# Two transformer blocks on eight cores: all four written-out instruction orders shifted in places, and one fill tied to VectorE's constants

## The chip, the cores and the metric

The kernel runs on all 8 cores of one Trainium2 chip, as one launch. Each core computes four of the 32 batches, with its own copy of all weights, and no core talks to another. The metric is the device time in microseconds of the slowest core; before the change it is 136.43 us, the median of 3 runs (136.42 to 136.44).

## The reference

x is (32, 128, 128), the context (32, 77, 128). Two blocks follow one another.

```python
# block 0: quantised attention, D = 128, H = 16 heads of 8
h1 = ln(x, ln1);  x = attn(h1, h1) + x          # self attention, 128 keys
h2 = ln(x, ln2);  x = attn(h2, context) + x     # 77 keys
h3 = ln(x, ln3);  a, g = split(h3 @ ff_w1 + ff_b1)
x = a * gelu(g) @ ff_w2 + ff_b2 + x
# attn: q, k, v are rounded to 8 bits by given steps; softmax of q.k * SCALE is rounded to
#       8 bits too; out = (that @ v) @ wo + bo
# block 1: the same without rounding
x = x + softmax(q(ln(x)) . k(ln(context)) * SCALE) @ v @ Wproj + bproj
x = x + gelu(ln(x) @ W1 + b1) @ W2 + b2
```

## The kernel before, in words

The kernel is written without a scheduler: each engine has a program of its own, and semaphores order them. For each of the engines TensorE, VectorE, ScalarE and GpSimd a table of text lines (`TENSOR_ORDER` L53, `VECTOR_ORDER` L250, `SCALAR_ORDER` L471, `POOL_ORDER` L610) lists the stages that it runs, one after the other: a line is a stage and the things that it is run for. An engine runs its list strictly in order, so whatever stands behind a waiting stage waits too.

There are two kinds of things. *Jobs* stand for a normalised input and its projections: a1.0 and a1.2 are the first attention's, of batches 0 and 1 and of batches 2 and 3; c2 and c3 the context's; a2.0 to a2.3 and a3.0, a3.1, a3.2 the second's and third's; f1.0, f1.1, f1.2 and f2.0, f2.2 the feed-forward layers'. *Units* 0 to 23 are half the heads (8) of one batch in one attention: 0 to 7 in the first, 8 to 15 in the second, 16 to 23 in the third, float one.

A job goes: `stats` and `normed` (VectorE; between them `rstd`, GpSimd), `T` (TensorE transposes), `hT` (ScalarE applies gain and offset), `proj` (TensorE), `y` (ScalarE scales), then on VectorE `quant` and `keys` (the rounded queries and the keys by head), `val`, `yv`, `qval` for the values. `bias` (GpSimd) adds the output's bias row to the residual x ahead of time; it waits for `normed` and for the DMA that lays the bias rows into all partitions (`rows`).

A unit goes: `S` (scores, two PSUM banks), `max`, `hi`, `lo` (VectorE: row maximum, in two bf16 parts), `fold` (TensorE adds it to the scores), `exp` (ScalarE), `half` (GpSimd adds the two halves of the keys), `sums`, `ri`, `rr` (VectorE: the scale of each head), then the scaling of the heads, which is shared between VectorE (`xd`), ScalarE (`xa`) and GpSimd (`xp`), `pT` (TensorE transposes; units have two, so pT 34 and pT 35 are unit 17's), `relu` (ScalarE reads them; in the third attention VectorE's `copyE` reads the second), `pv` (probabilities times values). Every second unit ends a batch: `oT`, `projout`, `res` (the residual). In the third attention `shift` (VectorE) takes the place of hi, lo and fold. `hidden`, `gelu`, `gate`, `ffout` and `ffres` are the feed-forward layers.

`keep` is a matmul of zeros (128x512) into a PSUM bank of the transposed probabilities, put in where TensorE would idle, to keep its clock up. There are 73. Its argument is the half unit ahead of which it stands, and it waits until that bank has been read (L1452 to L1455).

Ahead of the lists stand constants: GpSimd makes the identity, and fills `vbd[2]` with zeros (L961); VectorE makes the bf16 identity and the head columns (L1021 to L1023, then the semaphore `s_const`, for which TensorE's first matmul waits) and zeroes `vbd[0]` and `vbd[1]` (L1026).

Of the kernel before, what the change touches and what calls it, by code (L numbers as in the profile page):

```python
# [179 lines left out]
hidden f1.1.0 f1.1.1 f1.1.2 f1.1.3  # L180
# [63 lines left out]
keep 48 48 48
hidden f2.2.0 f2.2.1 f2.2.2
ffout f2.2.0
hidden f2.2.3
ffout f2.2.1 f2.2.2 f2.2.3"""
# [420 lines left out]
xp 20
half 22  # L670
xp 21
half 23
# [893 lines left out]
```

## Time and profile before

| | us |
|---|---|
| median of 3 runs | 136.43 (136.42 to 136.44) |
| the profiled execution | 136.02 |
| its span, slowest core | 134.2 |
| its span, fastest core | 132.3 |

| engine, slowest core | busy us | share of the span |
|---|---|---|
| TensorE | 120.9 | 90% |
| VectorE | 101.3 | 75% |
| ScalarE | 95.5 | 71% |
| GpSimd | 81.0 | 60% |

The span is from the first to the last instruction of a core; times in the rows count from its start. The profiled execution's own time is 1.8 us longer than its span. PE is TensorE, DVE VectorE, ACT ScalarE, POOL GpSimd.

### The profile page before, as it was taken

The page shows a single profiled execution, that of the slowest core. Times are in us where ns is not written, and L with a number is a line of the kernel's source. Part 1 is how long each engine was busy: PE and PEld are TensorE (multiplying, and loading weights), DVE is VectorE, ACT ScalarE, POOL GpSimd, SP SyncE. Part 2 cuts the span into 40 slices and gives each one's busy share as a digit, 9 for nine tenths or more (in the row PEclk, how much of TensorE's full clock was granted, in tenths as well). Part 3 has the DMA queues.
Part 4 walks back from the last instruction along what each step waited for, and adds up shares of the span by engine and source line. Part 5 has one row for each costly group of instructions (what it writes and reads, how often), then busy time and mean ns, then how long its engine had stood idle before and what let it go on. Part 6 is the DMA issues. An engine that isn't in the chain of part 4 may idle for free.

```text
span 134.2 us, 3000 instructions; the slowest of 8 cores (132.3 to 134.2 us)
## 1 busy us (share of the span) xinstructions
PE 120.9 (90%) x911; PEld 78.8 (59%) x911; DVE 101.3 (75%) x307; ACT 95.5 (71%) x208; POOL 81.0 (60%) x181
## 2 busy tenths in 40 slices
PE   0789899998989998998999999999998998899991
PEld 0245345454547675666669886468764655677581
DVE  5674898899999999999998655947995987722301
ACT  1213466997898999899999974598859588674250
POOL 7422009788898899789798634462378496910400
PEclk9999999999999999999999999999999999999999
DMA  3688700000000000000000000000000000000011
GB/s 96 140 137 241 236 3 2 0 5 0 2 2 0 5 0 0 2 5 0 0 0 7 0 0 5 0 0 2 0 2 5 0 0 0 5 0 0 3 43 39
DMA packets 3631, 3.32 MB, mean 25 GB/s; under 512 B 491, under 2 KB 2847, under 8 KB 3615
## 3 DMA queue, kind: packets, MB, share of 16 engines
q1 hardware_dynamic: 3039, 2.52, 6.8%
q10 hardware_dynamic: 576, 0.61, 2.6%
q8 instruction: 8, 0.13, 0.4%
q14 instruction: 8, 0.07, 0.2%
HBM read 2.86 MB, written 0.26 MB: 23 GB/s over the span
## 4 chain that ended last, share of the span: by engine, by line
PE 52%; DVE 22%; issue 12%; ACT 7%; POOL 5%; DVEq 0%; POOLq 0%; ACTq 0%
PE probsT L1448 9%; PE probsT L1455 9%; PE scores_or_hidden L1418 6%; PE prelude L1517 5%; PE out L1479 4%; PE scores_or_hidden L1496 4%; DVE neg_max L1127 4%; PE scores_or_hidden L1431 3%; PE prelude L1383 3%; PE prelude L1372 2%; DVE sums L1158 2%; PE scores_or_hidden L1498 2%; DVE exp L1185 2%; POOL exp L1009 2%; PE prelude L1400 2%
## 5 line engine op out<-in xcount | busy, mean ns | idle before, releaser
L1009 POOL TENSOR_SCALAR exp<-exp,inv_sums_dw 128x77 f32<-128x77 f32 (+1 forms) x96 | 32.1, 352 | 4.7 <-DVE inv_sums_dw L1178 3.5
L1001 POOL TENSOR_TENSOR half_sums<-exp 128x312 f32<-128x312 f32 (+1 forms) x24 | 23.6, 986 | 17.4 <-ACT exp L1300 11.9
L1448 PE MATMUL probsT<-ident,exp 128*77 128x128 f32 (+1 forms) x192 | 29.0, 279 | 2.2 <-ACT exp L1310 1.0
L1455 PE MATMUL probsT<-zeros,identb 128*128 128x512 bf16 x73 | 23.3, 424 | 4.6 <-DVE head_of_channel L1023 4.2
L1448 PEld LDWEIGHTS probsT<-ident,exp 128*77 128x77 f32 (+1 forms) x192 | 21.5, 145 | 9.8 <-issue 6.6
L1127 DVE TENSOR_REDUCE neg_max<-scores_or_hidden 128x8 f32<-128x616 f32 (+1 forms) x24 | 22.3, 931 | 1.5 <-PE scores_or_hidden L1418 1.3
L1310 ACT ACTIVATE exp<-exp,inv_sums_dw 128x77 f32<-128x77 f32 (+1 forms) x72 | 21.5, 365 | 2.4 <-DVE inv_sums_dw L1178 1.4
L1320 ACT ACTIVATE z_intT<-probsT,flip_c 128x512 bf16<-128x512 f32 (+1 forms) x32 | 21.5, 681 | 0.7 <-PE probsT L1448 0.7
L1300 ACT ACTIVATE exp<-scores_or_hidden,c_scores 128x1024 f32<-128x1024 f32 (+1 forms) x16 | 15.1, 941 | 0.7 <-PE scores_or_hidden L1431 0.6
L1255 ACT ACTIVATE normedT<-prelude,columns 128x128 f32<-128x128 f32 (+2 forms) x15 | 7.6, 508 | 10.3 <-PE prelude L1372 9.8
L1158 DVE TENSOR_REDUCE sums<-half_sums 128x8 f32<-128x312 f32 (+1 forms) x24 | 12.8, 532 | 2.2 <-POOL half_sums L1001 2.2
L1455 PEld LDWEIGHTS probsT<-zeros,identb 128*128 128x128 bf16 x73 | 7.3, 107 | 11.8 <-issue 7.5
L1431 PE MATMUL scores_or_hidden<-neg_max_parts,identb 128*128 128x512 bf16 (+1 forms) x64 | 13.8, 339 | 0.1
L1418 PE MATMUL scores_or_hidden<-k_by_head,q 32*128 32x308 f32 (+2 forms) x64 | 11.8, 404 | 1.2 <-ACT q L1274 0.5
L968 POOL TENSOR_TENSOR var_eps<-mean_var,eps 128x1 f32<-128x1 f32 (+2 forms) x15 | 2.9, 191 | 16.6 <-DVE mean_var L1067 16.6
L980 POOL TENSOR_TENSOR x<-x,rows 128x128 f32<-128x128 f32 (+1 forms) x14 | 8.2, 583 | 5.4 <-DMA rows<-in_rows 3.0
L1079 DVE TENSOR_SCALAR normed<-x,mean_var,rstd 128x128 f32<-128x128 f32 x20 | 7.5, 402 | 3.9 <-POOL rstd L972 3.8
L972 POOL TENSOR_TENSOR rstd<-var_eps,minus_half 128x1 f32<-128x1 f32 (+2 forms) x15 | 9.7, 644 | 1.2
L1185 DVE TENSOR_SCALAR exp<-exp,inv_sums_dw 128x77 f32<-128x77 f32 (+1 forms) x24 | 8.9, 398 | 0.1
L1479 PE MATMUL out<-expT,v_by_head 77*32 77x128 f32 x128 | 8.5, 275 | 0.0
L1418 PEld LDWEIGHTS scores_or_hidden<-k_by_head,q 32*128 32x128 bf16 (+1 forms) x64 | 4.1, 136 | 6.6 <-issue 4.2
L1431 PEld LDWEIGHTS scores_or_hidden<-neg_max_parts,identb 128*128 128x128 bf16 x64 | 5.6, 98 | 3.9 <-issue 0.5
(91 smaller groups left out, 215.3 us busy)
## 6 DMA issues: line engine op xcount, KB each, us to landing
w_att<-in_w_att SPq DMA_DIRECT2D x2, 256.0 KB, 9.8
ff_w<-in_ff_w SPq DMA_DIRECT2D x1, 512.0 KB, 11.0
mlp_w<-in_mlp_w SPq DMA_DIRECT2D x2, 256.0 KB, 11.0
rows<-in_rows ACTq DMA_DIRECT2D x1, 320.0 KB, 9.7
w_att<-in_w_att ACTq DMA_DIRECT2D x1, 256.0 KB, 3.4
x<-in_x SPq DMA_DIRECT2D x2, 128.0 KB, 3.6
ff_w<-in_ff_w SPq DMA_DIRECT2D x1, 256.0 KB, 12.3
out_x<-x SPq DMA_DIRECT2D x2, 128.0 KB, 1.8
```

Source lines behind the costliest of these rows:

```text
L1001: pool.tensor_tensor(halves[:, u.k % 2, :, 0:ne // 2], e[:, :, 0:ne // 2], e[:, :, ne // 2:ne], ALU.add).then_inc(s_half, 1)
L1009: last = pool.tensor_scalar(e, e, rr[:, u.k % 2, h:h + 1], rounding(u), ALU.mult, ALU.add)
L1127: dve.tensor_reduce(nm[:, u.k % 2, 0:2, 0:QH], S[:, bank:bank + 2, 0:QH * u.keys].rearrange("p b (h j) -> p b h j", h=QH), AX.X, ALU.max, ...
L1158: dve.tensor_reduce(sm[:, u.k % 2, :], halves[:, u.k % 2, :, 0:ne // 2], AX.X, ALU.add).then_inc(s_sum, 1)
L1300: act.activation(e, S[:, bank:bank + 2, 0:QH * u.keys].rearrange("p b (h j) -> p b h j", h=QH), ACT.Exp, scale=c_scores[:, u.layer:u.layer ...
L1310: last = act.activation(e, e, ACT.Copy, scale=rr[:, u.k % 2, h:h + 1], bias=rounding(u))
L1320: act.activation(zT[0:u.keys, u.k % 2, bank], pT[0:u.keys, bank], ACT.Relu, scale=-1.0, bias=flip_c[0:u.keys, 0:1]).then_inc(s_z, 1)
L1418: last = pe.matmul(S[:, bank + j, 0:QH * u.keys], qs[u.layer][quad, u.b, :], kbd[u.layer][quad, u.b, :, :].rearrange("c h j -> c (h j)"), ...
L1431: last = pe.matmul(S[:, bank + j, 0:QH * u.keys], identb[:, :], m.unsqueeze(2).to_broadcast([P, QH, u.keys]), start=False, stop=part == 1, ...
L1448: last = pe.transpose(pT[0:u.keys, h * P:(h + 1) * P], E[u.layer > 0][:, u.k % RING, h, 0:u.keys], ident[:, :])
L1455: pe.matmul(pT[:, QH * P * (q % 2):QH * P * (q % 2 + 1)], identb[:, :], zeros_b[:, :], start=True, stop=True)
L1479: last = pe.matmul(oT_ps[32 * q:32 * q + 32, :], vbd[L][:, QH * u.b + q, 32 * h:32 * h + 32], probs[:, (QH * j + h) * P:(QH * j + h + 1) * P],
```

## The change

The four lists hold the same stages as before, and 73 zeros matmuls as before; some stages stand a few places earlier or later. Beside the lists:

- GpSimd's fill of `vbd[2]` waits for `s_const`, VectorE's first constants.
- `keep` names a bank and not a half unit (4 and 5 are the two banks of the transposed probabilities; the list uses only these) and waits for the last reader of that bank, which `pT` now notes in `s_reader`.
- `sums` of a unit waits for `rr` of the unit before it (`s_rr`).
- `ffout` notes the reader of its bank already at its first part.

```diff
-TENSOR_ORDER = """keep 0 0 0 0 0 0 0
+TENSOR_ORDER = """keep 4 4 4 4 4 4 4 4 4 4 4 4
 T a1.0
...
-POOL_ORDER = """rstd a1.0 a1.2
+POOL_ORDER = """rstd a1.0
 bias a1.0
+rstd a1.2
...
             pool.memset(E[1][:, :, :, M:M + 1], 0.0).then_inc(s_zero, 1)
+            pool.wait_ge(s_const, 1)
             pool.memset(vbd[2][:, :, :].rearrange("j q e -> j (q e)"), 0.0).then_inc(s_zero, 1)
...
                 dve.wait_ge(s_half, u.k + 1)
+
+                wait(dve, s_rr, u.k - 1)
                 dve.tensor_reduce(sm[:, u.k % 2, :], halves[:, u.k % 2, :, 0:ne // 2], AX.X, ALU.add).then_inc(s_sum, 1)
...
-            s_reader = [(s_exp, 0)] * 4
+            s_reader = [(s_exp, 0)] * 6
...
                 last.then_inc(s_pT, 1)
-
-            def keep_clock(q):
-
-                bank_read(q // 2 - 1, q % 2)
-                pe.matmul(pT[:, QH * P * (q % 2):QH * P * (q % 2 + 1)], identb[:, :], zeros_b[:, :], start=True, stop=True)
+                s_reader[4 + j] = transposes_read(u, j)
+
+            def keep_clock(bank):
+
+                if bank == 6:
+                    wait(pe, *pre_reader)
+                    target = pre[:, :]
+                elif bank >= 4:
+                    wait(pe, *s_reader[bank])
+                    target = pT[:, QH * P * (bank - 4):QH * P * (bank - 3)]
+                else:
+                    wait(pe, *s_reader[bank])
+                    target = S[:, bank, :]
+                pe.matmul(target, identb[:, :], zeros_b[:, :], start=True, stop=True)
...
+                pre_reader = (s_ffres, i)
                 if m == CHUNKS - 1:
                     last.then_inc(s_ffout, 1)
-                    pre_reader = (s_ffres, i)
```

The moves of the lists that the prediction speaks of, beside those shown below: on VectorE, xd of units 10, 11, 13 and others goes behind the sums of the next unit, and rr 17 from behind the gates of f1.2 and copyE 16 to behind the first gate; on ScalarE, yv c2 goes from ahead of xa 0 to behind exp 4; on GpSimd, bias a3.2 goes ahead of half 18; on TensorE, pT 34 and 35 go ahead of S 19, S 21 ahead of pT 36, pT 39 ahead of pv 18, the two zeros matmuls ahead of pT 40 go, and one of the three ahead of pT 25; seven zeros matmuls around T f2.2 become one, and four stand behind the last ffout.

GpSimd, at the head of its list, before: the fill, then rstd of a1.0 (var_eps, rstd) and of a1.2, then bias a1.0 (x<-x,rows).

```order
L961 MEMSET v_by_head 77x2560
L968 TENSOR_TENSOR var_eps<-mean_var,eps 128x2 [waits stats,zeroed]
L972 TENSOR_TENSOR rstd<-var_eps,minus_half 128x2 [waits vareps]
L968 TENSOR_TENSOR var_eps<-mean_var,eps 128x2 [waits stats]
L972 TENSOR_TENSOR rstd<-var_eps,minus_half 128x2 [waits hn,vareps]
L980 TENSOR_TENSOR x<-x,rows 128x256 [waits loaded_rows,hn]
```

The same place now:

```order
L947 MEMSET v_by_head 77x2560 [waits dve_constants]
L954 TENSOR_TENSOR var_eps<-mean_var,eps 128x2 [waits stats,zeroed]
L958 TENSOR_TENSOR rstd<-var_eps,minus_half 128x2 [waits vareps]
L966 TENSOR_TENSOR x<-x,rows 128x256 [waits loaded_rows,hn]
L954 TENSOR_TENSOR var_eps<-mean_var,eps 128x2 [waits stats]
L958 TENSOR_TENSOR rstd<-var_eps,minus_half 128x2 [waits hn,vareps]
```

The addition that waits for the bias rows (loaded_rows) has moved ahead of rstd of a1.2. On VectorE the order at this place is the same in both: normed a1.2, which waits for that rstd, and then quant a1.0.

TensorE, from the head of its list, before: zeros matmuls (probsT<-zeros), T a1.0 (prelude<-ident,normed), proj a1.0 (prelude<-normedT,w_att), val a1.0 (prelude<-w_att,normedT), T a1.2, S 0 (scores_or_hidden<-k_by_head,q).

```order
L1455 MATMUL probsT<-zeros,identb 128x512 x7
L1372 MATMUL prelude<-ident,normed 128x128 x2
L1455 MATMUL probsT<-zeros,identb 128x512
L1383 MATMUL prelude<-normedT,w_att 128x256
L1385 MATMUL prelude<-normedT,w_att 128x256
L1455 MATMUL probsT<-zeros,identb 128x512 x5
L1400 MATMUL prelude<-w_att,normedT 128x128 x2
L1455 MATMUL probsT<-zeros,identb 128x512 x3
L1372 MATMUL prelude<-ident,normed 128x128 x2
L1418 MATMUL scores_or_hidden<-k_by_head,q 128x512 x2
```

The same place now:

```order
L1452 MATMUL probsT<-zeros,identb 128x512 x12
L1360 MATMUL prelude<-ident,normed 128x128 x2
L1452 MATMUL probsT<-zeros,identb 128x512 x3
L1371 MATMUL prelude<-normedT,w_att 128x256
L1373 MATMUL prelude<-normedT,w_att 128x256
L1452 MATMUL probsT<-zeros,identb 128x512
L1388 MATMUL prelude<-w_att,normedT 128x128 x2
L1452 MATMUL probsT<-zeros,identb 128x512 x2
L1360 MATMUL prelude<-ident,normed 128x128 x2
L1452 MATMUL probsT<-zeros,identb 128x512
L1406 MATMUL scores_or_hidden<-k_by_head,q 128x512 x4
```

More zeros matmuls stand ahead of proj a1.0 (15 where there were 8) and fewer behind it (4 up to the scores where there were 8), and S 1 follows S 0 directly.

TensorE near the end of its list, before: hidden f2.0.0 (scores_or_hidden<-normedT,mlp_w), pv 22, hidden f2.0.1, pv 23 (out<-expT,v_by_head), hidden f2.0.2, projout 11 (out<-w_att,outT), then ffout (prelude<-mlp_w,hidden).

```order
L1496 MATMUL scores_or_hidden<-normedT,mlp_w 128x256
L1479 MATMUL out<-expT,v_by_head 32x128 x8
L1496 MATMUL scores_or_hidden<-normedT,mlp_w 128x256
L1479 MATMUL out<-expT,v_by_head 32x128 x8
L1496 MATMUL scores_or_hidden<-normedT,mlp_w 128x256
L1487 MATMUL out<-w_att,outT 128x128
L1517 MATMUL prelude<-mlp_w,hidden 128x128 x2
```

The same place now:

```order
L1493 MATMUL scores_or_hidden<-normedT,mlp_w 128x256
L1476 MATMUL out<-expT,v_by_head 32x128 x16
L1493 MATMUL scores_or_hidden<-normedT,mlp_w 128x256
L1484 MATMUL out<-w_att,outT 128x128
L1514 MATMUL prelude<-mlp_w,hidden 128x128 x2
```

pv 23 follows pv 22 directly, and one hidden matmul, where there were two, stands between pv 22 and projout 11.

## Rows read from the trace of the kernel before

**Rows 1.** Spans of the cores: us from first to last instruction, mean granted clock.
```profile
core 3: 132.3 us, clock 1.000
...
core 5: 134.2 us, clock 1.000
```

**Rows 2.** Busy us by stretch, slowest core: PE, PEld, DVE, ACT, POOL, clock, DMA, GB/s.
```profile
30.00:40.00 10.00, 8.70 (x66) 4.71 (x66) 9.71 (x32) 8.60 (x19) 8.65 (x18) 1.00 0.01 2
70.00:80.00 10.00, 10.00 (x93) 8.80 (x91) 6.71 (x26) 8.96 (x22) 6.84 (x19) 1.00 0.01 2
```

**Rows 3.** Timeline of VectorE, core 5: start, us, instruction, count, idle before and releaser.
```profile
9.08 0.60 DVE L1079 TENSOR_SCALAR normed<-x,mean_var,rstd 128x128 f32<-128x128 f32 x2 [0.56 <-POOL rstd L972]
...
11.95 0.43 DVE L1088 TENSOR_SCALAR low_qk<-y_qk 128x512 bf16<-128x512 f32 x1 [2.27 <-ACT y_qk L1269]
...
20.68 1.23 DVE L1127 TENSOR_REDUCE neg_max<-scores_or_hidden 128x8 f32<-128x1024 f32 x1 [0.43 <-PE scores_or_hidden L1418]
```

**Rows 4.** Timeline of VectorE, core 3, the same two stages.
```profile
10.75 0.43 DVE L1088 TENSOR_SCALAR low_qk<-y_qk 128x512 bf16<-128x512 f32 x1 [1.07 <-ACT y_qk L1269]
...
18.79 1.23 DVE L1127 TENSOR_REDUCE neg_max<-scores_or_hidden 128x8 f32<-128x1024 f32 x1 [0.43 <-PE scores_or_hidden L1418]
```

**Rows 5.** Timeline of TensorE, core 5: its first matmuls, and those ahead of val a1.0.
```profile
4.21 3.15 PE L1455 MATMUL probsT<-zeros,identb 128*128 128x512 bf16 x7 [4.21 <-DVE head_of_channel L1023]
...
10.65 2.28 PE L1455 MATMUL probsT<-zeros,identb 128*128 128x512 bf16 x5
```

**Rows 6.** Timeline of TensorE, core 3: zeros matmuls ahead of val a1.0, and val a1.0.
```profile
9.49 1.24 PE L1455 MATMUL probsT<-zeros,identb 128*128 128x512 bf16 x5
10.77 0.71 PE L1400 MATMUL prelude<-w_att,normedT 128*128 128x128 f32 x4
```

**Rows 7.** Timeline of GpSimd and VectorE, core 5: the fill and the constants.
```profile
1.75 2.23 POOL L961 MEMSET v_by_head<- 77x2560 f32 x1
1.77 2.28 DVE L1022 CAST identb<-ident 128x128 bf16<-128x128 f32 x1
```

**Rows 8.** Timeline of GpSimd, core 5: rstd a1.2 and bias a1.0.
```profile
8.07 0.20 POOL L968 TENSOR_TENSOR var_eps<-mean_var,eps 128x2 f32<-128x2 f32 x1 [1.39 <-DVE mean_var L1067]
8.35 0.70 POOL L972 TENSOR_TENSOR rstd<-var_eps,minus_half 128x2 f32<-128x2 f32 x1
12.08 0.88 POOL L980 TENSOR_TENSOR x<-x,rows 128x256 f32<-128x256 f32 x1 [3.03 <-DMA rows<-in_rows]
```

**Rows 9.** Timeline of GpSimd, bias a1.0 on core 3, then on core 6.
```profile
11.94 0.72 POOL L980 TENSOR_TENSOR x<-x,rows 128x256 f32<-128x256 f32 x1 [2.90 <-DMA rows<-in_rows]
...
12.64 0.81 POOL L980 TENSOR_TENSOR x<-x,rows 128x256 f32<-128x256 f32 x1 [3.41 <-DMA rows<-in_rows]
```

**Rows 10.** Timeline of TensorE, core 5: its longest idle time after 12.7 us.
```profile
31.17 0.63 PE L1448 MATMUL probsT<-ident,exp 128*128 128x128 f32 x4 [0.55 <-DVE exp L1185]
```

**Rows 11.** Timeline of VectorE, core 5: xd 10.
```profile
59.74 1.03 DVE L1185 TENSOR_SCALAR exp<-exp,inv_sums_dw 128x77 f32<-128x77 f32 x2
```

**Rows 12.** Timeline of all engines, core 5: xp 17 and T a3.2.
```profile
94.55 1.25 POOL L1009 TENSOR_SCALAR exp<-exp,inv_sums_dw 128x77 f32<-128x77 f32 x4 [3.28 <-DVE inv_sums_dw L1178]
...
99.54 0.44 PE L1372 MATMUL prelude<-ident,normed 128*128 128x128 f32 x2
```

**Rows 13.** Timeline of TensorE and VectorE, core 5: pT 41 and shift 23.
```profile
110.58 0.66 PE L1448 MATMUL probsT<-ident,exp 128*77 128x128 f32 x4
...
111.35 0.80 DVE L1150 TENSOR_TENSOR exp<-scores_or_hidden,neg_max 128x616 f32<-128x616 f32 x1 [0.86 <-PE probsT L1448]
```

**Rows 14.** Timeline of all engines, core 5: hidden f2.0.1, pv 23, projout 11, res 11.
```profile
120.74 0.70 PE L1496 MATMUL scores_or_hidden<-normedT,mlp_w 128*128 128x256 f32 x2
...
121.37 1.07 PE L1479 MATMUL out<-expT,v_by_head 77*32 77x128 f32 x16
...
122.90 0.46 PE L1487 MATMUL out<-w_att,outT 128*128 128x128 f32 x2
...
123.40 0.29 DVE L1200 TENSOR_TENSOR x<-out,x 128x128 f32<-128x128 f32 x1 [3.58 <-PE out L1487]
```

More of the change, by code:

```diff
@@ L70 @@
 proj c2
-keep 0 0 0
+keep 5
+S 3
 val c2
-S 3
 fold 2
-keep 0
-pT 0 1
+pT 0
+keep 5
+pT 1
 S 4
@@ L80 @@
 pv 0
-keep 3 3
 pT 3
 fold 4
+keep 4 4
 S 5
-pT 4
-pv 1
-keep 5 5
+pv 1
+keep 4
+pT 4
 projout 0
+pT 5
 S 6
-pT 5
 fold 5
-keep 6 6 6 6
+keep 4 5 4
 pT 6
+pv 2
 T a2.0
-pv 2
 S 7
+keep 4 4
 proj a2.0
 pT 7
+keep 4
 fold 6
-keep 8
 pv 3
-keep 8 8 8
+projout 1
 T c3
-pT 8 9
-projout 1
+pT 8
 fold 7
+pT 9
 proj c3
+keep 4
 S 8
+keep 4
 pT 10 11
@@ L164 @@
 projout 5
+hidden f1.0.1
 pT 26
-hidden f1.0.1 f1.0.2
+hidden f1.0.2
 pT 27
+pv 12
 hidden f1.0.3
-pv 12
 ffout f1.0.0 f1.0.1
-pT 28
-ffout f1.0.2
-pT 29
+pT 28 29
 pv 13
-ffout f1.0.3
+ffout f1.0.2 f1.0.3
 pT 30
@@ L178 @@
 pT 31
+hidden f1.1.0 f1.1.1 f1.1.2 f1.1.3
 projout 6
[L180 removed]
 ffout f1.1.0 f1.1.1 f1.1.2 f1.1.3
@@ L233 @@
 hidden f2.0.0
-pv 22
+pv 22 23
 hidden f2.0.1
-pv 23
-hidden f2.0.2
 projout 11
 ffout f2.0.0
-hidden f2.0.3
+hidden f2.0.2 f2.0.3
 ffout f2.0.1 f2.0.2 f2.0.3
-keep 48 48 48 48
 T f2.2
[L244 to L248, printed above, removed]
+keep 4
+hidden f2.2.0 f2.2.1 f2.2.2 f2.2.3
+ffout f2.2.0 f2.2.1 f2.2.2 f2.2.3
+keep 4 4 4 4"""
 VECTOR_ORDER = """stats a1.0
@@ L257 @@
 qval a1.0
-max 0
+max 0 1
 hi 0
 lo 0
-max 1
+hi 1
 quant a1.2
-hi 1
 lo 1
@@ L275 @@
 ri 1
+quant c2
+rr 1
 max 3
-rr 1
 hi 3
-quant c2
 lo 3
+max 4
 xd 1
-max 4
+hi 4
 sums 2
-hi 4
+lo 4
 ri 2
-lo 4
 rr 2
 keys c2
+sums 3
 xd 2
-sums 3
+ri 3
 max 5
-ri 3
+rr 3
 hi 5
 res 0
-rr 3
+xd 3
 lo 5
+sums 4
 stats a2.0
 max 6
-xd 3
-sums 4
+ri 4
 normed a2.0
-ri 4
 stats c3
+hi 6
 rr 4
-hi 6
 lo 6
@@ L308 @@
 normed c3
+hi 7
 xd 4
 sums 5
-hi 7
+lo 7
 ri 5
-lo 7
+res 1
 rr 5
-xd 5
-quant a2.0
-res 1
-stats a2.1
+quant a2.0
+stats a2.1
+xd 5
 sums 6
@@ L330 @@
 qval c2
-ri 7
+rr 7
+quant a2.1
 lo 9
-rr 7
 res 2
-quant a2.1
 xd 7
+max 10
 stats a2.2
-max 10
 hi 10
 lo 10
+sums 8
+max 11
+ri 8
 normed a2.2
-max 11
-sums 8
 hi 11
-ri 8
+rr 8
 sums 9
 lo 11
-rr 8
 ri 9
@@ L354 @@
 quant a2.2
+xd 9
 sums 10
-xd 9
+ri 10
 normed a2.3
+rr 10
 max 12
-ri 10
 hi 12
-rr 10
 lo 12
+sums 11
 xd 10
-sums 11
+ri 11
 max 13
-ri 11
+rr 11
 hi 13
-rr 11
 lo 13
-xd 11
 quant a2.3
 sums 12
+xd 11
+max 14
 res 4
-max 14
+hi 14
 ri 12
-hi 14
 lo 14
@@ L382 @@
 normed f1.0
+hi 15
 sums 13
 ri 13
-hi 15
+lo 15
 rr 13
-lo 15
 xd 13
 sums 14
+res 5
 ri 14
-res 5
 rr 14
 xd 14
+gate f1.0.0
+sums 15
+gate f1.0.1
 stats f1.1
-sums 15
-gate f1.0.0
 ri 15
-gate f1.0.1
 rr 15
-gate f1.0.2
 xd 15
-gate f1.0.3
+gate f1.0.2 f1.0.3
 normed f1.1
@@ L421 @@
 rr 16
+sums 17
 gate f1.2.0
-sums 17
+rr 17
 gate f1.2.1 f1.2.2 f1.2.3
 copyE 16
-rr 17
 max 18
@@ L445 @@
 sums 20
+rr 20
 max 22
-rr 20
-shift 22
 copyE 19
 sums 21
+shift 22
+rr 21
 max 23
-rr 21
 shift 23
+copyE 20
 sums 22
-copyE 20
+res 9
 rr 22
-res 9
 stats f2.0
+copyE 21
 sums 23
 rr 23
-copyE 21
 normed f2.0
@@ L621 @@
 rstd a2.0
+bias a2.0
 half 5
@@ L624 @@
 xp 4
-bias a2.0
 half 6
 xp 5
+half 7
 rstd a2.1
-half 7
 xp 6
@@ L632 @@
 xp 7
+half 8
 rstd a2.2
-half 8 9 10
+half 9 10
 xp 8
@@ L639 @@
 xp 10
-bias a2.1
 half 12
-bias a2.2
 xp 11
+bias a2.1 a2.2
 half 13
@@ L656 @@
 bias f1.1
-rstd a3.1
+rstd a3.1 f1.2
+half 16 17
+xp 16
 bias a3.0 a3.1
-rstd f1.2
+xp 17
 bias f1.2
-half 16 17
-xp 16 17
 rstd a3.2
-half 18
 bias a3.2
-half 19
+half 18 19
 xp 18 19
 half 20 21
[L669 to L672, printed above, removed]
+xp 20 21
+half 22 23
 xp 22
```

141 lines of the change are left out of this document (66 added, 75 removed).

## Prediction

> **What bounds the kernel now.** First look at the cores [rows 1]: the time is that of the slowest, 134.2 us on core 5 (cores 0 and 7 show the same), while core 3 needs 132.3. Then at the busy time by stretches [rows 2]: VectorE works 9.71 of 10 us from 30 to 40 us, TensorE 10.00 of 10 from 70 to 80. Two engines carry the kernel in turn and neither has slack, so a delay at the head should reach the end whole. The two cores prove it. On core 5 VectorE quantises a1.0 at 11.95 and takes unit 2's row maximum (max 2) at 20.68 [rows 3]; on core 3 at 10.75 and 18.79 [rows 4]. That is 1.89 us at max 2, and the spans are 1.9 apart. The cause is TensorE's clock: the five zeros matmuls ahead of val a1.0 take 2.28 us on core 5 [rows 5], which is the 1.2 GHz level, and 1.24 us on core 3 [rows 6], the 2.4 GHz level. (The clock figure of the windows reads 1.00 even there, so the level is read from the matmuls.) The head is therefore where a microsecond counts one for one; the reader should judge the change there first.
>
> **The change, part by part.**
>
> *The fill.* VectorE's CAST of the identity takes 2.28 us while GpSimd's fill of 2.23 us runs, and both end together near 4.0 [rows 7]. With the fill behind the constants, CAST and reduction should take some tenths, and the first zeros matmul moves from 4.21 [rows 5] by something between 0 and 1.8 us. It is worth nothing at the end, because the next item makes the head wait for something later. What hides it is that wait of about 3 us; without the cover the gain would be up to 1.8. The fill itself would end near 4.7; GpSimd's next work needs VectorE's statistics, after 5 us.
>
> *rstd a1.2 behind bias a1.0.* This is the item that decides. GpSimd used to compute the variance sum and the power for a1.2 from 8.07 to 9.05, and then to stand idle 3.03 us at bias a1.0 until the DMA of the bias rows landed, at 12.08 [rows 8]. That wait cost nothing, since nothing near it was queued behind it. Now rstd a1.2 is queued behind it. VectorE's normed a1.2 waits for rstd a1.2, and normed a1.2 stands ahead of quant a1.0 on VectorE, so the whole first chain (quant, keys, S 0, max 0) waits for a DMA of which it reads nothing. Over the cores the addition starts at 11.94 on core 3 and 12.64 on core 6 [rows 9]; I count the latest, as the slowest core is timed. From there: 0.72 for the addition [rows 9], 0.98 for the two instructions of rstd (8.07 to 9.05, [rows 8]), 0.5 for normed a1.2 until the next instruction may start (0.60 less the overlap, [rows 3]): 12.64 + 0.72 + 0.98 + 0.5 = 14.85, against 11.95 now. ScalarE's y a1.0, for which quant a1.0 waits today, is done by then.
>
> From quant a1.0 to max 2 it is 8.73 us on core 5 and 8.04 on core 3. I take 7.5: T a1.2 and its hT are now finished before the scores, so proj a1.2 no longer waits for hT in this stretch, an estimate of half a microsecond off 8.04. So max 2 comes at 22.35 against 20.68: **+1.7**. Bounds: +0.9 (a landing as on core 3, 7.5) to +2.2 (core 6, 8.04).
>
> *TensorE's hole.* On core 3 val a1.0 ends at 11.48 [rows 6]; two zeros matmuls follow, to about 11.9. Then T a1.2 must wait for normed a1.2, whose two instructions end near 14.95 on the latest core: 3.0 us idle. After 0.7 us of T and one zeros matmul come 0.7 us more until the keys are there for S 0. No zeros matmul was put into this hole. What it does to the clock no row shows directly. After the rise the longest idle time is 0.55 us and the matmuls behind it are fast [rows 10]; the only longer one is the 4.21 us ahead of the first matmul, and the matmuls behind that are slow [rows 5]. Bounds: 0, and the 1.9 us between the spans of cores 3 and 5, which is what the low level costs when it covers T a1.0, the first projection and six zeros matmuls. A hole of 3.0 is nearer to 4.21 than to 0.55, so I take the low level, and of its price 1.5, since only proj a1.2, three zeros matmuls, val a1.2 and fold 0 lie on the path: **+1.5**.
>
> The Trainium skill, page "TensorE: Matmul & The Clock Gate", Part 1, calls the throttled level the default, which activity releases and an idle engine falls back to. By that rule the 1.5 is paid; by the rows alone it stands between 0 and 1.9, and no run here shows a fall in mid-kernel. It speaks against this change, whose earlier start buys the rise and whose hole may sell it again.
>
> *The later moves.* They should give something back, and I put it together from waits that the rows show.
> - Units 10 to 14: VectorE's own scaling (xd) goes behind the sums of the next unit. Today its two instructions at 59.74 take 1.03 us [rows 11], as they share the time with GpSimd's half sum; behind the sums that half sum is over. But the sums wait for it instead, so I count 0.6 for all five units with the one zeros matmul less ahead of pT 25 (0.22). Bounds 0 and 1.0.
> - rr 17 goes ahead of three gates: today GpSimd's xp 17 sits idle 3.28 us for it and T a3.2 starts at 99.54 [rows 12]. pT 34 and 35 can then run ahead of S 19, and pv 17 and T a3.2 move up by an estimated 0.5. Late next is normed a3.2 behind its rstd.
> - S 21 goes ahead of pT 36, pT 39 ahead of pv 18, and two zeros matmuls ahead of pT 40 go: shift 23 on VectorE sits idle 0.86 us for pT 41 [rows 13]. I count 0.5; VectorE itself is late next.
> - pv 23 goes directly behind pv 22. Today a hidden matmul of f2.0 holds it from 120.74 to 121.37, and VectorE's last attention residual, at 123.40 after 3.58 us of idling, hangs on it through projout 11 [rows 14]: 0.63 plus what the next hidden matmul delays projout, 0.8.
>
> Sum **-2.4**; bounds 0 and -3.3.
>
> At nothing: the new wait of sums for rr of the unit before (same engine, earlier in its list; directly behind it at three places, 0.1 each if the overlap of neighbours is lost); bias a3.2 ahead of half 18 (half 18 then waits for normed a3.2, and rr 18 has slack behind S 20's projection; 0.5 without it); yv c2 later on ScalarE (its slot is free until T a2.0); fewer zeros matmuls around T f2.2 (they only fill waits); four of them behind the last ffout (the residual and the output's DMA run beside them).
>
> *The sum* against the profiled execution of 136.02 us (span 134.2 and 1.8 around it): +1.7 + 1.5 - 2.4 = +0.8, so 136.8. The median of the runs stands 0.41 above that execution, so 136.43 + 0.8 = **137.2 us**.
>
> **The rivals.**
> - *The clock holds.* TensorE keeps 2.4 GHz through the hole, and the later moves pay more than the rows' landing costs: 136.43 + 1.7 - 2.4 = 135.7, faster than before. It decides at the first matmuls behind T a1.2: the three zeros matmuls behind proj a1.2 0.22 apart and not 0.43. For it: T a1.2 and a zeros matmul break the hole in two. Against it: 3.0 us is five times any idle time that the level outlived here. Chance 0.28.
> - *The moves give next to nothing back.* VectorE is full from 30 to 70, and an instruction moved out of one wait stands in another; with 0.4 given back it is 136.43 + 1.7 + 1.5 - 0.4 = 139.2. For it: rows 2. Against it: 3.28 and 3.58 us of idling that moved work can use. Chance 0.14.
> - *The rows don't bind*, because they land before y a1.0: then the head starts early on every core, as on core 3, and the time is 136.43 - 1.9 - 2.4 = 132.1. Against it: the DMA's issue is untouched and the landing is at 11.94 or later in rows 8 and 9. Chance 0.04.
>
> **How the numbers follow.** My forecast has 0.54, with its own range of 136.2 to 138.2. A difference of 0.2%, 0.27 us, is about what a measurement can tell from none. Of the forecast 0.40 lies above that, 0.08 within, 0.06 below; of the first rival 0.04, 0.04 and 0.20; the second is all slower, the third all faster. Together: slower 0.58, same 0.12, faster 0.30. The range 134.9 to 139.0 leaves out the third rival, the best fifth of the first and half of the second.
>
> **What the profile would show.** Right: GpSimd idle at bias a1.0 until about 12 us with rstd a1.2 behind it; VectorE idle from about 8 to 13.5 or later ahead of normed a1.2, and quant a1.0 near 14 to 15; TensorE idle about 3 us ahead of T a1.2; zeros matmuls behind proj a1.2 0.43 apart; max 2 near 22 to 24; from there to the end 2 us or more shorter than now. Wrong: quant a1.0 before 12.5; zeros matmuls 0.22 apart behind the hole; or a stretch from max 2 to the end that is as long as today's 113.5 us (134.2 less 20.68).

## The result, and the profile after

The changed kernel takes **137.45 us** (median of four runs, 135.87 to 137.75; the profiled execution 137.34) against 136.43: ratio 1.009, 95% interval 1.007 to 1.0109. It is slower by 0.9%, 0.25 us from the forecast of 137.2. Of the five executions on record four took 137.34 to 137.75, against 136.33 to 136.44 before, and one took 135.87. The ratios here and below leave out executions in which one half of the chip's cores took longer at a lower clock than the other half; here that takes out 137.34 and 135.87, though this kernel's own falls of the clock, shown below, can make such halves too, so its interval rests on 137.56 to 137.75 alone.

The view of the cores, after: span and mean granted clock. They answer to [rows 1].

```profile
core 0: 132.3 us, clock 0.987
core 1: 130.7 us, clock 1.000
...
core 3: 130.3 us, clock 0.998
...
core 5: 135.2 us, clock 0.962
...
core 7: 134.0 us, clock 0.975
```

The clocks of 0.962 to 0.987 are this kernel's own doing, as shown further down; the 0.998 of core 3 comes from its last 2 us.

Cores 1 to 3 now need 130.5 on average (130.3 to 130.7), less than any core before; cores 4 to 7 need 133.7 to 135.2. So the change helps and hurts at once, and the question for the reader is what sets the two groups apart.

**The waiting rows.** The timeline of GpSimd, VectorE and TensorE on core 7, after; the groups follow in the order of the engines. They answer to [rows 3, 5, 8].

```profile
12.90 0.72 POOL L966 TENSOR_TENSOR x<-x,rows 128x256 f32<-128x256 f32 x1 [6.22 <-DMA rows<-in_rows]
...
13.85 0.71 POOL L958 TENSOR_TENSOR rstd<-var_eps,minus_half 128x2 f32<-128x2 f32 x1
...
14.59 0.60 DVE L1065 TENSOR_SCALAR normed<-x,mean_var,rstd 128x128 f32<-128x128 f32 x2 [5.43 <-POOL rstd L958]
15.11 0.42 DVE L1074 TENSOR_SCALAR low_qk<-y_qk 128x512 bf16<-128x512 f32 x1
...
23.83 1.23 DVE L1113 TENSOR_REDUCE neg_max<-scores_or_hidden 128x8 f32<-128x1024 f32 x1 [0.44 <-PE scores_or_hidden L1406]
...
15.34 0.66 PE L1360 MATMUL prelude<-ident,normed 128*128 128x128 f32 x2 [3.43 <-DVE normed L1065]
...
17.39 1.22 PE L1371 MATMUL prelude<-normedT,w_att 128*128 128x256 f32 x2
...
19.25 1.18 PE L1452 MATMUL probsT<-zeros,identb 128*128 128x512 bf16 x3
```

Read down the chain: GpSimd sits idle 6.22 us for the bias rows, VectorE 5.43 for GpSimd's rstd, TensorE 3.43 for VectorE's normed. Behind the hole proj a1.2 takes 1.22 for its first two matmuls and the three zeros matmuls 1.18. The same places on core 3, where the rows land at 10.41:

```profile
10.41 0.72 POOL L966 TENSOR_TENSOR x<-x,rows 128x256 f32<-128x256 f32 x1 [3.74 <-DMA rows<-in_rows]
...
12.63 0.42 DVE L1074 TENSOR_SCALAR low_qk<-y_qk 128x512 bf16<-128x512 f32 x1
...
20.19 1.23 DVE L1113 TENSOR_REDUCE neg_max<-scores_or_hidden 128x8 f32<-128x1024 f32 x1 [0.43 <-PE scores_or_hidden L1406]
...
12.86 0.41 PE L1360 MATMUL prelude<-ident,normed 128*128 128x128 f32 x2 [0.94 <-DVE normed L1065]
...
14.68 0.70 PE L1371 MATMUL prelude<-normedT,w_att 128*128 128x256 f32 x2
...
15.65 0.81 PE L1452 MATMUL probsT<-zeros,identb 128*128 128x512 bf16 x3
```

The hole is 0.94 us there, and the matmuls stay fast: 0.70 and 0.81. From quant a1.0 (L1074) to max 2 (L1113 at 20.19 and 23.83) core 3 needs 7.56 us and core 7 8.72, so the fall of the clock costs 1.16; on the other four cores that fell it is 1.05 to 2.0, core 5 the most. What the chain of waits says of core 7 in that stretch (start, us, what) is one long piece, the transfer of the bias rows:

```profile
2.23 10.54 DMA rows<-in_rows
...
12.90 0.04 POOL x L966
```

**The clock.** Busy time by stretches on core 5, after (PE, PEld, DVE, ACT, POOL, granted clock, DMA share, GB/s):

```profile
13.00:16.00 3.00, 1.02 (x5) 0.39 (x5) 2.14 (x9) 0.56 (x1) 0.71 (x2) 0.79 0.82 262
16.00:19.00 3.00, 3.00 (x10) 1.74 (x11) 2.77 (x6) 0.27 (x1) 0.00 (x0) 0.50 0.04 13
...
43.00:46.00 3.00, 1.83 (x12) 1.16 (x13) 3.00 (x11) 2.38 (x5) 2.02 (x4) 0.91 0.00 0
46.00:49.00 3.00, 3.00 (x11) 1.84 (x9) 1.81 (x8) 1.52 (x4) 1.46 (x4) 0.53 0.02 5
```

0.50 is the 1.2 GHz level. It follows the hole ahead of T a1.2, and it comes **a second time**, at 45 us, where the prediction had nothing. TensorE's timeline there, core 5:

```profile
42.32 0.39 PE L1476 MATMUL out<-z_intT,v_by_head 128*32 128x128 bf16 x8
43.17 0.49 PE L1484 MATMUL out<-w_att,outT 128*128 128x128 f32 x2 [0.46 <-ACT outT L1317]
43.97 0.46 PE L1357 MATMUL prelude<-ident,context_normed 77*128 77x77 f32 x4 [0.31 <-DVE context_normed L1065]
44.27 0.60 PE L1436 MATMUL probsT<-ident,exp 128*128 128x128 f32 x4
45.56 1.89 PE L1419 MATMUL scores_or_hidden<-neg_max_parts,identb 128*128 128x512 bf16 x4 [0.69 <-DVE neg_max_parts L1128]
```

The rows are pv 3, projout 1, T c3, pT 8 and fold 7. Between them TensorE idles 0.46, 0.31 and 0.69 us. Before, three zeros matmuls stood behind pv 3 and pT 9 ahead of fold 7; the change took the three away, and put projout 1 directly behind pv 3 and pT 9 behind fold 7. fold 7 now takes 1.89, at the low level. The same place before, on core 5 (pv 3, the three zeros matmuls, fold 7): fold 7 takes 1.03.

```profile
40.03 0.40 PE L1479 MATMUL out<-z_intT,v_by_head 128*32 128x128 bf16 x8
40.37 0.82 PE L1455 MATMUL probsT<-zeros,identb 128*128 128x512 bf16 x3
...
42.39 1.03 PE L1431 MATMUL scores_or_hidden<-neg_max_parts,identb 128*128 128x512 bf16 x4
```

After the change core 7 has the same idle times as core 5 and keeps its clock; from max 2 to max 8 it needs 24.16 us, core 5 needs 25.76. Of these 1.6 us 1.2 are left at the end (max 2 to the end of the span: 111.33 on core 5, 110.13 on core 7).

**The later part.** Core 7 once more, the end: T a3.2, shift 23, pT 44 and 45, pv 22 with pv 23, projout 11, res 11. They answer to [rows 12 to 14].

```profile
101.89 0.41 PE L1360 MATMUL prelude<-ident,normed 128*128 128x128 f32 x2 [0.15 <-DVE normed L1065]
...
116.50 1.09 PE L1436 MATMUL probsT<-ident,exp 128*77 128x128 f32 x8
...
120.56 1.54 PE L1476 MATMUL out<-expT,v_by_head 77*32 77x128 f32 x32
...
122.56 0.46 PE L1484 MATMUL out<-w_att,outT 128*128 128x128 f32 x2
...
113.10 0.80 DVE L1136 TENSOR_TENSOR exp<-scores_or_hidden,neg_max 128x616 f32<-128x616 f32 x1 [0.49 <-PE probsT L1436]
...
123.06 0.29 DVE L1188 TENSOR_TENSOR x<-out,x 128x128 f32<-128x128 f32 x1 [2.15 <-PE out L1484]
```

VectorE's wait ahead of res 11 is 2.15 (3.58 before, [rows 14]), that ahead of shift 23 0.49 (0.86, [rows 13]). Measured from stage to stage on core 5 before and core 7 after:

| stretch | before | after | difference |
|---|---|---|---|
| max 2 to max 15 | 46.12 | 46.00 | -0.12 |
| max 15 to T a3.2 | 32.74 | 32.06 | -0.68 |
| T a3.2 to shift 23 | 11.81 | 11.21 | -0.60 |
| shift 23 to res 11 | 12.05 | 9.96 | **-2.09** |
| res 11 to the end | 10.82 | 10.90 | +0.08 |
| together | 113.54 | 110.13 | **-3.41** |

### The profile page after: what moved, and what is told of

Read it like the earlier page. It is cut to its first block, busy times and chain, and to the rows that moved or that the text cites. A ratio compares the mean times of both kernels' runs of the same rounds, so it can differ in the third digit from the quotient of the medians.

```text
span 135.2 us, 3022 instructions; the slowest of 8 cores (130.3 to 135.2 us)
## 1 busy us (share of the span) xinstructions
PE 120.4 (89%) x911; PEld 80.1 (59%) x911; DVE 98.8 (73%) x307; ACT 96.7 (71%) x208; POOL 80.4 (59%) x181
## 4 chain that ended last, share of the span: by engine, by line
PE 44%; DVE 16%; issue 13%; ACT 9%; POOL 8%; DMA 7%; ACTq 1%; POOLq 0%; DVEq 0%
PE probsT L1436 8%; DMA rows<-in_rows 7%; PE probsT L1452 6%; PE scores_or_hidden L1406 4%; PE prelude L1514 4%; PE scores_or_hidden L1419 4%; PE scores_or_hidden L1493 4%; DVE neg_max L1113 4%; PE prelude L1371 3%; POOL exp L995 3%; ACT exp L1298 3%; DVE k_by_head L1087 2%; POOL rstd L958 2%; DVE sums L1146 2%; ACT exp L1288 2%
## 5 line engine op out<-in xcount | busy, mean ns | idle before, releaser
L1452 PE MATMUL probsT<-zeros,identb 128*128 128x512 bf16 x73 | 24.9, 435 | 2.3 <-DVE head_of_channel L1009 2.3
L1436 PEld LDWEIGHTS probsT<-ident,exp 128*77 128x77 f32 (+1 forms) x192 | 22.3, 147 | 6.9 <-issue 3.5
L1113 DVE TENSOR_REDUCE neg_max<-scores_or_hidden 128x8 f32<-128x616 f32 (+1 forms) x24 | 22.1, 926 | 3.0 <-PE scores_or_hidden L1406 2.6
L1419 PE MATMUL scores_or_hidden<-neg_max_parts,identb 128*128 128x512 bf16 (+1 forms) x64 | 15.0, 360 | 1.2 <-DVE neg_max_parts L1128 1.1
L1243 ACT ACTIVATE normedT<-prelude,columns 128x128 f32<-128x128 f32 (+2 forms) x15 | 7.6, 509 | 11.2 <-PE prelude L1360 10.6
L1065 DVE TENSOR_SCALAR normed<-x,mean_var,rstd 128x128 f32<-128x128 f32 x20 | 6.5, 348 | 10.8 <-POOL rstd L958 10.8
L1406 PE MATMUL scores_or_hidden<-k_by_head,q 32*128 32x308 f32 (+2 forms) x64 | 11.2, 416 | 1.3 <-DVE k_by_head L1087 0.4
L1257 ACT ACTIVATE y_qk<-prelude,round_c,inv_deltas 128x256 f32<-128x256 f32 (+2 forms) x9 | 4.5, 519 | 5.4 <-PE prelude L1373 4.3
L1360 PE MATMUL prelude<-ident,normed 128*128 128x128 f32 x20 | 5.3, 320 | 3.2 <-DVE normed L1065 2.6
## 6 DMA issues: line engine op xcount, KB each, us to landing
w_att<-in_w_att SPq DMA_DIRECT2D x2, 256.0 KB, 10.8
ff_w<-in_ff_w SPq DMA_DIRECT2D x1, 512.0 KB, 10.8
```

The lines of the kernel that those rows point to most:

```text
L1113: dve.tensor_reduce(nm[:, u.k % 2, 0:2, 0:QH], S[:, bank:bank + 2, 0:QH * u.keys].rearrange("p b (h j) -> p b h j", h=QH), AX.X, ALU.max, ...
L1406: last = pe.matmul(S[:, bank + j, 0:QH * u.keys], qs[u.layer][quad, u.b, :], kbd[u.layer][quad, u.b, :, :].rearrange("c h j -> c (h j)"), ...
L1419: last = pe.matmul(S[:, bank + j, 0:QH * u.keys], identb[:, :], m.unsqueeze(2).to_broadcast([P, QH, u.keys]), start=False, stop=part == 1, ...
L1436: last = pe.transpose(pT[0:u.keys, h * P:(h + 1) * P], E[u.layer > 0][:, u.k % RING, h, 0:u.keys], ident[:, :])
L1452: pe.matmul(target, identb[:, :], zeros_b[:, :], start=True, stop=True)
```

## The experiments

The theory: the rows' landing, put ahead of rstd a1.2, costs what the change loses, directly and through TensorE's clock; the later moves give back more than forecast; the second fall decides the slowest core. Rivals: the landing alone (the clock's fall has no price), and the clock at pv 3 alone.

**rstd a1.2 back ahead of bias a1.0**, all else as changed.

```diff
-POOL_ORDER = """rstd a1.0
+POOL_ORDER = """rstd a1.0 a1.2
 bias a1.0
-rstd a1.2
```

> The change with one move undone: GpSimd's rstd a1.2 again ahead of bias a1.0. Theory (the first chain waits for the rows' DMA, and TensorE's clock falls in the hole that this leaves): quant a1.0 starts by 11, TensorE has no idle time over 0.6 us ahead of T a1.2, no core is at the low level between 13 and 20 us, max 2 comes near 18.3 to 19.0; with the 110.1 us that the change needs from max 2 to the end the spans are 128.5 to 129.5, up to 131 where the clock still falls near 45 us, so 130.3 to 132.8 us in all. Rival (the fill's wait, or the new wait of sums, is what costs): the time stays above 135.

As expected: 131.78 us (131.24 to 132.55), ratio 0.9663 (0.9621 to 0.9706). GpSimd's timeline, core 3:

```profile
8.34 0.70 POOL L957 TENSOR_TENSOR rstd<-var_eps,minus_half 128x2 f32<-128x2 f32 x1
12.04 0.81 POOL L965 TENSOR_TENSOR x<-x,rows 128x256 f32<-128x256 f32 x1 [3.00 <-DMA rows<-in_rows]
```

The rows still land at 10.8 to 12.3 and nobody is queued behind them: quant a1.0 comes at 10.74 to 11.12, max 2 at 18.78 to 19.17, and seven cores need 128.8 to 129.2 us. On one core the clock falls between 41 and 45 us, and it needs 130.5. This one line of the order is worth 5.7 us, so it is the cause; what follows takes it apart.

**Zeros matmuls in the hole**, rstd a1.2 left behind the rows.

```diff
 val a1.0
-keep 4 4
+keep 4 4 4 4 4 4 4 4 4 4 4 4 4 4 4 4
 T a1.2
-keep 4
+keep 4 4 4 4
 S 0 1
```

> The change with 14 more zeros matmuls ahead of T a1.2 and 3 more behind it; rstd a1.2 still behind the rows. Theory: quant a1.0 stays at 12.6 to 15.1 but no core is at the low level between 13 and 20 us, max 2 comes 7.5 us after quant a1.0 (8.6 to 9.5 in the change where the clock fell), and the time is 1.0 to 1.3 us below the change, near 136.3; a second low stretch near 45 us may stay. Rival (the clock's fall has no price, TensorE waits anyway): the time of the change, 137.5.

135.47 us (134.92 to 135.64, and one of 138.62), ratio 0.9916 (0.9889 to 0.9943). TensorE's timeline, core 3:

```profile
11.33 3.62 PE L1452 MATMUL probsT<-zeros,identb 128*128 128x512 bf16 x16
14.78 0.38 PE L1360 MATMUL prelude<-ident,normed 128*128 128x128 f32 x2
15.00 1.03 PE L1452 MATMUL probsT<-zeros,identb 128*128 128x512 bf16 x4
```

No core falls between 13 and 20 us, though quant a1.0 still waits until 12.5 to 14.45 for the rows; max 2 comes at 21.8 to 22.2. Without the first fall the kernel thus gains 2.0 us at the median over the changed one, 0.8 more than expected. So the landing alone is not the whole price. What is left isn't the landing alone either: the 16 zeros matmuls hold T a1.2 until 14.77 or later on every core, also where quant a1.0 came at 12.5, so only on the core with the latest rows (core 3, max 2 7.55 behind quant a1.0) does the landing set max 2. Two cores still lose to the second fall (43 to 47.5 us, spans 133.2 against 131.9 to 132.4).

**Zeros matmuls behind pv 3**, the hole left as it is.

```diff
 pv 3
+keep 5 5
 projout 1
+keep 5
 T c3
 pT 8
+keep 5 5 5
 fold 7
```

> The change with six more zeros matmuls between pv 3 and fold 7, where before had three behind pv 3. Theory (the idle time there drops the clock a second time on the core whose phase is unlucky, and that core sets the time): no core at the low level between 43 and 50 us, the first fall stays, max 2 to the end 110 us on every core, slowest span near 134.0, time 135.7 to 136.2, and the scatter of the runs smaller. Rival (the second fall comes from elsewhere, or the slowest core is slow from the first fall alone): the time stays at 137.3 to 137.8.

135.95 us (135.75 to 136.44), ratio 0.9977 (0.9953 to 1.0001), as expected. TensorE, core 5, the place of the second fall:

```profile
43.25 0.60 PE L1439 MATMUL probsT<-ident,exp 128*128 128x128 f32 x4
43.69 0.81 PE L1455 MATMUL probsT<-zeros,identb 128*128 128x512 bf16 x3
44.55 1.04 PE L1422 MATMUL scores_or_hidden<-neg_max_parts,identb 128*128 128x512 bf16 x4
```

fold 7 takes 1.04 again and no core falls a second time; from max 2 to the end every core needs 110. The first fall stays on every core of the profiled execution. In the changed kernel's own executions, too, four of five (137.34 to 137.75) have cores with a mean clock of 0.962, which is that of core 5 with its two falls, and the slowest core is one of them; the one without took 135.87. (Only the 137.34 has a trace, so for the others this is read from the mean clock alone.) The second fall is worth about 1.5 us to the median of the changed kernel.

**Both repairs**: rstd a1.2 first, and the zeros matmuls behind pv 3 (the first and the third diff together).

> Both repairs: the change with rstd a1.2 ahead of bias a1.0, and six more zeros matmuls between pv 3 and fold 7. Theory: no low level from proj a1.0 to the end on any core; max 2 at 18.8 to 19.2 as with the first repair alone, the stretch to the end 110.1 us, spans 128.8 to 129.3, time 130.4 to 131.0, a microsecond below the first repair alone (131.8, where a core with a low stretch at 41 to 45 us set the time) and the runs closer together. Rival (six zeros matmuls more delay fold 7 as much as they save): 131.5 or more.

131.33 us (131.21 to 131.4, six runs), ratio 0.9618 (0.9591 to 0.9646), 0.3 above what was expected, with every core at clock 1.000 and spans of 128.8 to 129.3. The second repair gives 0.45 on top of the first, where a microsecond was expected: by the mean clocks the first alone has the second fall in two of its four executions only. This kernel beats both, and is called the repaired change below.

**The kernel before, with bias a1.0 ahead of rstd a1.2** (the reverse of the first diff, on the kernel before).

> The kernel before with one move only: bias a1.0 ahead of rstd a1.2. Theory: quant a1.0 2.2 us behind the rows' landing, so at 13 to 15; TensorE idle 2 to 3 us ahead of T a1.2, and the clock low there on some cores, or not yet up; max 2 at 22 to 24, and with the 113.5 us that before needs from there spans of 136 to 137.5 on the slowest core, time 137.8 to 139.3, slower than the change. Rival (the wait is hidden behind the late clock on the cores that set the time): 136.4 to 137.

139.71 us, ratio 1.0235 (1.0191 to 1.028), 0.4 above the upper end: six cores fall between 14 and 22.5, and quant a1.0 comes at 13.7 to 14.5 on them. On core 3 the rows landed at 9.44, it did not fall, and its span is 132.6, as before. Core 4 did not fall either, with a landing at 12.12: its zeros matmuls were still slow and ran until 14.3, so that only 0.31 us of idle time was left, and it needs 135.4 where the cores with nearly the same landing (12.13 to 12.33) need 137.4 to 137.9. The move costs 3.3 us by itself, and what it costs on a core depends on the landing and on what TensorE has left to do until then.

**The fill's wait alone**, on the kernel before.

```diff
             pool.memset(E[1][:, :, :, M:M + 1], 0.0).then_inc(s_zero, 1)
+            pool.wait_ge(s_const, 1)
             pool.memset(vbd[2][:, :, :].rearrange("j q e -> j (q e)"), 0.0).then_inc(s_zero, 1)
```

> The kernel before with only the fill's wait for VectorE's constants. Theory: the first zeros matmul starts at 2.3 where it was 4.2, the clock rises before proj a1.0 on most cores, quant a1.0 comes near 10.8 on those as on core 3 of before; slowest span 132.3 to 133.5, time 134.2 to 135.5. Rival (the fill, now later, blocks VectorE's zeroing and delays the first statistics): first statistics after 5.4 us, time 136.4 or more.

A miss: 136.83 us, ratio 1.003 (1.0004 to 1.0056). The cast and TensorE's head, core 4:

```profile
1.77 0.16 DVE L1023 CAST identb<-ident 128x128 bf16<-128x128 f32 x1
...
2.27 2.96 PE L1456 MATMUL probsT<-zeros,identb 128*128 128x512 bf16 x7 [2.27 <-DVE head_of_channel L1024]
7.36 0.44 PE L1373 MATMUL prelude<-ident,normed 128*128 128x128 f32 x2 [2.13 <-DVE normed L1080]
...
8.55 1.19 PE L1384 MATMUL prelude<-normedT,w_att 128*128 128x256 f32 x2 [0.53 <-ACT normedT L1256]
```

The cast falls from 2.28 to 0.16 and the zeros matmuls start at 2.27. But seven of them end near 5.2, TensorE then idles 2.13 us until the input is there, and proj a1.0 runs at 1.19, the low level. By the lengths of the matmuls the clock was up on cores 4 to 6 by T a1.0 (0.44) and fell again between 8 and 9.5 us; on the others it rose only between 10.6 and 13.7. The rival's reason isn't seen: the first statistics come at 4.80 to 4.83 on six cores. The earlier start buys nothing without matmuls to bridge it.

**The same, with the change's head of TensorE's list** (12 zeros matmuls ahead of T a1.0, 3 behind it, S 0 1 together).

> The kernel before with the fill's wait and the change's zeros matmuls at the head of TensorE's list (12, 3, 1, 2, then 1 ahead of S 0 and S 1 together), all else as before. Theory: the clock is up before proj a1.0 on every core and stays; quant a1.0 at 10.7 to 11.1, max 2 at 18.8 to 19.2, then before's 113.5 us: spans 132.3 to 132.8, time 134.1 to 134.6. With the 131.8 and about 130.7 of the repaired change this leaves 3.4 us to the later moves. Rival (the later moves give back little, and the head is what the repairs won): the time comes to 132 or below.

134.85 us (134.58 to 136.13), ratio 0.9895 (0.9835 to 0.9954): quant a1.0 at 10.74 to 10.82 and max 2 at 18.8 on six cores, and 113.5 us from there to the end, as before. (The kernel before does this now and then by itself: one of its executions on record took 134.81 with every core at 132.3 to 133.0.) The other two had their x late (first statistics at 5.24 and 5.74, spans 132.8 and 133.3), and the time is 0.25 above what was expected. With the repaired change at 131.33 this splits the change: the head (fill and zeros matmuls) -1.6, the later moves -3.5, and what the two repairs undo +6.1 (137.45 against 131.33), of which the rows' wait with its fall of the clock is 5.7 and the second fall the rest.

**The repaired change without the fill's wait.**

> Both repairs, but the fill not waiting for VectorE's constants. Theory: first zeros matmul at 4.2, twelve of them then end near 9.3 as they run at the low level, T a1.0 at about 9 where it was 7.4, quant a1.0 near 12.2, max 2 near 20, spans 130 to 130.8, time 131.8 to 132.8, 1.3 to 2 above the run with both repairs. Rival (the fill's wait is worth nothing, the clock rises in time anyway): the time of that run, 130.4 to 131.0.

133.06 us, ratio 0.9745 (0.971 to 0.9779), 0.3 above the range. The first zeros matmul is back at 4.21 and T a1.0 waits for the twelve until 8.1 to 9.28. The wait, called worth nothing, is worth 1.7 us once its cover is gone.

**The tail, taken apart** on the repaired change: pv 23 behind a hidden matmul again, pT 43 behind pv 20 again, and both.

```diff
-pv 22 23
-hidden f2.0.1
+pv 22
+hidden f2.0.1
+pv 23
+hidden f2.0.2
 projout 11
 ffout f2.0.0
-hidden f2.0.2 f2.0.3
+hidden f2.0.3
```

> The repaired change with pv 23 back behind a hidden matmul, as the kernel before has it. Theory (the part of the tail's gain that the prediction had named is worth 0.8 to 0.9 us: the hidden matmul of 0.63 and the pitch of the two pv): 132.2, that is 0.9 above 131.33, and shift 23 to res 11 goes from 9.97 to about 10.9. Rival (all of the tail's 2.1 us hang on this one move): 133.4, and shift 23 to res 11 near 12.05. Rival (VectorE is late anyway, the move is worth nothing): 131.3.

```diff
-pT 43
 pv 20
-pT 44 45
+pT 43 44 45
```

> The repaired change with pT 43 back behind pv 20. Theory (the copy of unit 21's second half waits for pT 43, and pT 45 for that copy, so the early pT 43 is the part of the tail that the prediction did not count): 132.1, that is 0.8 above 131.33; shift 23 to pv 21 goes from 4.40 back to about 5.2, shift 23 to res 11 from 9.97 to about 10.8. Rival (the early pT 43 changes nothing, the pitch of the pv is all): 131.3 and 9.97.

> The repaired change with both moves undone. Theory (the two add up to the tail's 2.1 us, of which some 0.3 is neither): 133.0 to 133.4, and shift 23 to res 11 11.7 to 12.05. Rival (they overlap, each alone gives back most of it): below 132.6.

132.87 us for the first (ratio 0.9744, 0.9727 to 0.9761), 131.92 and 132.05 for the second (two executions of six, no interval), 133.19, 133.44 and 134.77 for the third (three of eight, ratio 0.9808, 0.9767 to 0.9849). From shift 23 to res 11: 9.97 with neither, 11.11 to 11.14 with the first, 10.58 with the second, 11.72 with both. So pv 23 is worth 1.15, pT 43 0.6, and they add up to 1.75 of the 2.09; the rest of 0.34 was not tried. The first's 132.87 is 0.67 above its expectation, of which 0.25 is this stretch; the profiled execution's slowest cores, 0 and 7, are those where x landed late (first statistics at 5.90 and 5.69 instead of 4.80). Whether that explains the rest in the other executions, which have no trace, is not shown. How pT 43 pays is seen in the second, core 7 (pT 44, 45 and the copy of unit 21's second half):

```profile
111.89 0.69 DVE L1182 COPY expT<-probsT 77x512 f32<-77x512 f32 x1 [1.04 <-PE probsT L1437]
...
112.63 0.66 PE L1437 MATMUL probsT<-ident,exp 128*77 128x128 f32 x4 [0.34 <-DVE expT L1182]
```

VectorE waits 1.04 us for pT 43, and pT 45 0.34 for the copy that VectorE then makes. With pT 43 ahead of pv 20, pT 44 and 45 run as one group of 1.09 (116.50 in the rows of the changed kernel), with no idle time between.

## Why the prediction was right, and where two errors cancelled

*The fill* was put at nothing in this change, and the record agrees, though the changed kernel without the fill's wait was not run: TensorE starts at 2.27 instead of 4.21, but quant a1.0 comes at 12.63 to 15.11 behind the rows, and without the fill's wait, in the repaired change, it comes at 11.44 to 12.85, earlier on every core. The cover named, the wait for the rows, is the true one: with it gone the fill's wait is worth 1.7 us. The bound of 1.8 holds.

*The rows' landing* was right in its chain and to 0.3 us in its size. The latest landing is 12.90 (12.64 taken), quant a1.0 at 15.11 is 2.21 behind it, as in the sum (14.85 less 12.64), and from there to max 2 it is 7.56 where the clock holds (7.5 taken).

*The clock hole* was right in its mechanism and nearly in its size: 1.05 to 2.0 on five cores of eight, 1.5 forecast with 1.9 as the upper bound, and max 2 at 23.83 (core 7) and 23.89 (core 5) where 22.35 + 1.5 = 23.85 was expected. That it fits to 0.04 is luck: on core 7, with the latest landing, the rows cost +2.0 and the fall 1.16; on core 5, where they landed at 12.13, the rows cost +1.2 and the fall 2.0. Against 1.7 and 1.5 each is off by 0.3 to 0.5, one way and the other. The rule of the Trainium skill that the prediction weighed (page "TensorE: Matmul & The Clock Gate", Part 1: the throttled level is the default, an idle engine falls back to it) is borne out on these five cores. On cores 1 to 3, with idle times of 0.56 to 1.28 ahead of T a1.2 and some 0.75 behind it, the clock held, so there the rival that the clock holds was the true one; core 0, with 1.56 and 0.76, fell. The rival lost because the slowest core is timed.

*The later moves* were the mis-sized term: -3.41 against -2.4, just past the bound of -3.3. Stretch by stretch: from max 8 to max 15, where the moves of units 10 to 14 lie, it is 21.99 before and 21.84 after, so the stretch gave 0.15 and not 0.6. The second rival's reason holds there, as the rows show (before on core 5, then after on core 7: lo 13, then xd 10, a half sum of GpSimd, lo 13):

```profile
62.22 0.17 DVE L1142 TENSOR_TENSOR neg_max_parts<-neg_max,neg_max_parts 128x8 bf16<-128x8 f32 x1
...
64.02 0.42 DVE L1173 TENSOR_SCALAR exp<-exp,inv_sums_dw 128x77 f32<-128x77 f32 x2
...
65.39 0.85 POOL L987 TENSOR_TENSOR half_sums<-exp 128x312 f32<-128x312 f32 x1 [0.53 <-ACT exp L1288]
...
65.45 0.81 DVE L1128 TENSOR_TENSOR neg_max_parts<-neg_max,neg_max_parts 128x8 bf16<-128x8 f32 x1
```

xd 10 went from 1.03 ([rows 11]) to 0.42, as hoped, but lo 13, which now starts beside the half sum and ends with it, went from 0.17 to 0.81. Over the stretch the twelve instructions of xd fell from 4.80 us to 3.59, and the seven of lo rose from 1.68 to 2.58. The stretch to T a3.2 gave 0.68 and that to shift 23 0.60, against 0.5 each. The term that was mis-sized is the last, pv 23 directly behind pv 22, put at 0.8. The move itself gave 1.15, since pv 22 and pv 23 as one group take 1.54 where each alone takes 1.07. And pT 43, which moves ahead of pv 20, stood in none of the terms and gave 0.6.

*What was missed* is the second fall behind pv 3. The three zeros matmuls lost there stood in no term, and the fall that they had prevented cost 1.2 us on the slowest core. It nearly cancels the 1.0 that the later moves gave beyond the forecast: +3.2 at max 2, +1.2 and -3.4 make the +1.0 of the span (134.2 to 135.2), where +1.7 + 1.5 - 2.4 = +0.8 was predicted. Without that fall the time would have been near the 135.87 of the execution whose clocks show none and the 135.95 of the experiment, some 0.5 below before, which the experiment's interval (up to 1.0001) doesn't quite tell from none. That the number is within 0.25 us is luck to that extent: two of its terms, the later moves and the fall left out, were off by a microsecond each, in opposite directions.

## What to carry to other kernels

When an instruction is put behind one that waits for a DMA, cost it from the DMA's latest landing over all cores and not from the profile's slowest core: the wait that hurt nobody becomes everybody's. Here the addition that waits for the rows started anywhere from 9.44 to 13.40 us over the cores of all traces. List every filler matmul that an edit takes away and the idle time that it filled, also where the filler's total stays the same: here 73 in both, and the three that were missing behind pv 3 decided the slowest core. And an early start pays only if work is there to carry it on to the first real matmul.

## What the runs showed of the hardware that was not expected

- A fill of GpSimd held VectorE's 128x128 cast for its whole length: 2.28 us beside it, 0.16 without. In the changed kernel VectorE's own fills of 1.12 us each ran beside the same fill (2.18 to 4.41). The Trainium skill, page "SBUF — State Buffer", section "Who interferes with whom", tells of a port pair that GpSimd and some of VectorE's operations share and that whoever is first holds for the whole instruction; the cast agrees with that.
- TensorE's clock fell after idle time in pieces (0.46, 0.31 and 0.69 us with a projection and eight transposes between on core 5, and 1.56 and 0.76 us around T a1.2 on core 0), and held on other cores with the same pieces (core 7) or little less (1.28 and 0.75 on core 1). Zeros matmuls that stop 2 us before the work can raise the clock and lose it again ahead of the first projection (cores 4 and 5 with the fill's wait alone: T a1.0 at 0.44, proj a1.0 at 1.19).
- Two groups of 16 small matmuls (pv 22 and 23) took 1.54 us in one piece, against 1.07 each when a hidden matmul stood between them; why was not tried.
